# Attention FM: the head of the kernel rearranged (two fills from the given table, joins on ScalarE, both table copies stored together)

## The diff under test

The table is cut into 125 runs of 100 rows instead of 128 runs of 96 with a tail, so the separate tail goes. ScalarE instead of VectorE joins the columns. Each joined piece is stored to both copies at once. Fills 0 and 1 gather from emb_v (32 separate gathers of linear weights at the end instead of 16), fills from 2 on from both copies. In fills 0 and 1 a gather waits for the fourth before it; later ones do not wait so. The vectors at_b, p and at_h are loaded as rows and turned on TensorE. VectorE instead of ScalarE copies the first rows to V. The Gram products of fill 1 move behind round 5 of that fill.

```diff
-RUN = VOCAB // 128 // 4 * 4
-PIECES = 4
-PIECE = RUN // PIECES
-MAIN = 128 * RUN
-TAIL_RUN = 4
-PLAIN_FILLS = 1
-TAIL = (VOCAB - MAIN) // TAIL_RUN
-COPIES, SPREAD_FROM = 2, 4
+RUN, PIECES = 100, 4
+PIECE, SPAN = RUN // PIECES, VOCAB // RUN
+PLAIN_FILLS = 2
+COPIES = 2
-LANES, IN_FLIGHT, HELD_FILLS = 4, 3, 4
+LANES, HELD_FILLS = 4, 2
...
         def store_piece(eng, n, k):
-            eng.dma_start(piece(copy(n), k), joined[:, k * PIECE:(k + 1) * PIECE, :]).then_inc(table_stored[n], 16)
+            eng.dma_start(piece(copy(n), k), joined[:, k * PIECE:(k + 1) * PIECE, :]).then_inc(table_stored, 16)
...
-            sp.dma_start(tail[:, :, 1:1 + EMB], last_rows(emb_v)).then_inc(tail_loaded, 16)
-            sp.wait_ge(w1_joined, 4)
+            sp.dma_start(w0_sb[:, :], w0.to_broadcast([QUARTERS, 1])).then_inc(w0_loaded, 16)
+            sp.wait_ge(w1_joined, 2)
             for k in range(PIECES):
                 sp.wait_ge(rows_joined[k], 1)
-                store_piece(sp, 0, k)
-            sp.wait_ge(tail_loaded, 16)
-            store_tail(sp, 0)
-            sp.wait_ge(table_stored[0], 16 * (PIECES + 1))
-            for k in range(PIECES):
-                store_piece(sp, 1, k)
-            store_tail(sp, 1)
+                for n in range(COPIES):
+                    store_piece(sp, n, k)
...
-                            if held and n >= IN_FLIGHT:
-                                pool.wait_ge(rows_landed[(n - IN_FLIGHT) % LANES], 16 * ((n - IN_FLIGHT) // LANES + 1))
+                            if held and n >= LANES:
+                                pool.wait_ge(rows_landed[n % LANES], 16 * (n // LANES))
...
-            pool.wait_ge(idx_ready, 4)
-            pool.wait_ge(table_stored[0], 16 * (PIECES + 1))
+            pool.wait_ge(idx_ready, 2)
             gather(1)
+            pool.wait_ge(spread_ready, 1)
+            pool.wait_ge(table_stored, 16 * COPIES * PIECES)
             pool.wait_ge(first_turned, 2)
             gather(2)
             for t in range(3, FILLS):
-                if t == SPREAD_FROM:
-                    pool.wait_ge(spread_ready, 1)
-                    pool.wait_ge(table_stored[1], 16 * (PIECES + 1))
                 pool.wait_ge(rows_turned, t - 2)
...
-            for k in range(PIECES):
-                dve.wait_ge(raw_loaded[k], 16)
-                r0, r1 = k * PIECE, (k + 1) * PIECE
-                nc.vector.tensor_copy(joined[:, r0:r1, 1:1 + EMB], raw[:, r0:r1, :]).then_inc(rows_joined[k], 1)
+            dve.wait_ge(columns_ready, 1)
+            nc.vector.tensor_copy(columns[:, :], Z[:, 0, 0, 0:3]).then_inc(columns_kept, 1)
...
+            def first_keep_v(g):
+
+                dve.wait_ge(first_turned, g + 1)
+                nc.vector.tensor_copy(V[0][:, g * GROUP:(g + 1) * GROUP, :], SG[1][:, :, :]).then_inc(first_v, 1)
...
-                nc.scalar.dma_start(bias[lo:hi, :], at_b.rearrange("(h o) -> h o", o=1)).then_inc(bias_loaded, 16)
-                nc.scalar.dma_start(pcol[lo:hi, :], p).then_inc(p_loaded, 16)
-                nc.scalar.dma_start(hcol[lo:hi, :], at_h).then_inc(h_loaded, 16)
+            for n, vector in enumerate((at_b.rearrange("(o h) -> o h", o=1), p.rearrange("h o -> o h"), at_h.rearrange("h o -> o h"))):
+                for half in range(2):
+                    nc.scalar.dma_start(vectors[n:n + 1, half * 64:half * 64 + 64], vector).then_inc(vectors_loaded, 16)
...
+            act.wait_ge(w1_loaded, 16)
+            for c in (0, 1 + EMB):
+                nc.scalar.copy(joined[:, :, c], raw_w1[:, :]).then_inc(w1_joined, 1)
+            for k in range(PIECES):
+                act.wait_ge(raw_loaded[k], 16)
+                r0, r1 = k * PIECE, (k + 1) * PIECE
+                nc.scalar.copy(joined[:, r0:r1, 1:1 + EMB], raw[:, r0:r1, :]).then_inc(rows_joined[k], 1)
...
-                    if first and r == 5:
-                        grams(0, 0)
+                    if isinstance(t, int) and t <= 1 and r == 5:
+                        grams(t, parity)
...
-                    if r == ROUNDS - 1 and not last:
+                    if r == ROUNDS - 1 and not first and not last:
                         grams(t + 1, 1 - parity)
```

More of the change, by code:

```diff
@@ L129, in afm_kernel @@
         w_sb = sb("w_sb", [128, HID])
-        bias = sb("bias", [128, 1])
-        hcol = sb("hcol", [128, 1])
-        pcol = sb("pcol", [128, 1])
+        vectors = sb("vectors", [3, 128])
+        columns = sb("columns", [128, 3])
+        bias, pcol, hcol = [columns[:, n:n + 1] for n in range(3)]
         pmask = sb("pmask", [128, 2])
@@ L156, in afm_kernel @@
         copy_at = sb("copy_at", [128, 1])
[L157 to L160, removed]
+        raw_w1 = sb("raw_w1", [SPAN, RUN])
+        joined = sb("joined", [SPAN, RUN, JOINT])
         rows = [sb(f"rows{i}", [128, TILES, 2, ROW]) for i in range(2)]
@@ L168, in afm_kernel @@
         H = sb("H", [128, H_SLOTS, 2, 2 * COLS])
-        raw = H[:, RAW_SLOT:H_SLOTS, :, :].rearrange("p s h c -> p (s h c)")[:, 0:RUN * EMB].rearrange("p (r e) -> p r e", e=EMB)
+        raw = H[0:SPAN, RAW_SLOT:H_SLOTS, :, :].rearrange("p s h c -> p (s h c)")[:, 0:RUN * EMB].rearrange("p (r e) -> p r e", e=EMB)
         gram = [sb(f"gram{i}", [128, GROUP, FIELDS]) for i in range(2)]
@@ L190, in afm_kernel @@
         rows_joined = [sem(f"rows_joined{k}") for k in range(PIECES)]
-        tail_loaded = sem("tail_loaded")
         w1_joined = sem("w1_joined")
-        table_stored = [sem(f"table_stored{n}") for n in range(COPIES)]
+        table_stored = sem("table_stored")
         copy_chain = sem("copy_chain")
@@ L196, in afm_kernel @@
         w_loaded = sem("w_loaded")
-        h_loaded = sem("h_loaded")
-        p_loaded = sem("p_loaded")
-        bias_loaded = sem("bias_loaded")
+        vectors_loaded = sem("vectors_loaded")
+        columns_ready = sem("columns_ready")
+        columns_kept = sem("columns_kept")
         w0_loaded = sem("w0_loaded")
@@ L252, in piece @@
         def piece(dram, k):
-            return dram[0:MAIN, :].rearrange("(p r) k -> p r k", p=128)[:, k * PIECE:(k + 1) * PIECE, :]
-        def last_rows(dram):
-            return dram[MAIN:VOCAB, :].rearrange("(p r) k -> p r k", r=TAIL_RUN)
+            return dram.rearrange("(p r) k -> p r k", p=SPAN)[:, k * PIECE:(k + 1) * PIECE, :]
         def load_idx(eng, q):
@@ L270, in store_piece @@
         def store_piece(eng, n, k):
-            eng.dma_start(piece(copy(n), k), joined[:, k * PIECE:(k + 1) * PIECE, :]).then_inc(table_stored[n], 16)
-        def store_tail(eng, n):
-            eng.dma_start(last_rows(copy(n)), tail[:, :, :]).then_inc(table_stored[n], 16)
+            eng.dma_start(piece(copy(n), k), joined[:, k * PIECE:(k + 1) * PIECE, :]).then_inc(table_stored, 16)
         @block.sync
@@ L348, in _ @@
             for t in range(3, FILLS):
-                if t == SPREAD_FROM:
-                    pool.wait_ge(spread_ready, 1)
-                    pool.wait_ge(table_stored[1], 16 * (PIECES + 1))
                 pool.wait_ge(rows_turned, t - 2)
-                pool.wait_ge(w1_kept, 2 * (t - 1 - PLAIN_FILLS))
+                if t - 2 >= PLAIN_FILLS:
+                    pool.wait_ge(w1_kept, 2 * (t - 1 - PLAIN_FILLS))
                 gather(t, paced=True)
@@ L404, in _ @@
             dve.wait_ge(idx_ready, 4)
-            spread = joint_idx[:, :].rearrange("p (a m) -> p a m", m=NM)[:, :, SPREAD_FROM * FILL_M:NM]
+            spread = joint_idx[:, :].rearrange("p (a m) -> p a m", m=NM)[:, :, PLAIN_FILLS * FILL_M:NM]
             nc.vector.tensor_scalar(spread, spread, copy_at[:, 0:1], None, ALU.add).then_inc(spread_ready, 1)
@@ L419, in _, with loaded_consts @@
             nc.vector.tensor_scalar(upper_first[:, :], upper[:, :], first_half[:, :], None, ALU.mult).then_inc(mask_chain, 1)
[L420 to L432, removed]
+            def loaded_consts():
+                dve.wait_ge(mask_chain, 6)
+                dve.wait_ge(columns_kept, 1)
+                for half in range(2):
+                    rng = slice(64 * half, 64 * half + 64)
+                    last = nc.vector.tensor_copy(pmask[rng, half:half + 1], pcol[rng, :])
+                last.then_inc(pmask_ready, 1)
+                dve.wait_ge(score_w_cleared, 1)
+                for half in range(2):
+                    rng = slice(64 * half, 64 * half + 64)
+                    own = slice(HALF_FIELDS * half, HALF_FIELDS * half + HALF_FIELDS)
+                    last = nc.vector.tensor_scalar(score_w[rng, :, own], own_step[rng, :, own], hcol[rng, 0:1], None, ALU.mult)
+                last.then_inc(consts_ready, 1)
+            def first_keep_v(g):
+                dve.wait_ge(first_turned, g + 1)
+                nc.vector.tensor_copy(V[0][:, g * GROUP:(g + 1) * GROUP, :], SG[1][:, :, :]).then_inc(first_v, 1)
             def mask_gram(t, parity):
@@ L464, in products @@
                     if first and r in (0, STEPS // 2):
+                        first_keep_v(g)
```

(23 more changed lines are left out.)

## The computation

```python
V = emb_v[x]                                  # F=32 fields, B=2048, K=64
iu, ju = np.triu_indices(F, k=1)
VV = V[iu] * V[ju]                            # 496 pairs
hid = jax.nn.relu(jnp.einsum('pbk,kh->pbh', VV, at_w) + at_b)
score = jnp.einsum('pbh,ho->pbo', hid, at_h)
pooled = jnp.sum(VV * score, axis=0)
at_fm_score = pooled @ p
fm1 = w0 + jnp.sum(w1[x], axis=0)
prob = jax.nn.sigmoid(at_fm_score + fm1)
```

## Baseline

| what | value |
|---|---|
| time, median of 3 runs | 825.55 us (821.87 to 826.0) |
| profiled execution, its own time | 825.68 us, span in the trace 823.7 us |
| busy, share of the span | PE 93%, DVE 87%, ACT 76%, POOL 67% |
| mean granted TensorE clock | 0.987 |
| chain of waits, by engine | PE 84%, DMA 9%, POOL 4% |

### Its profile

One profiled execution on the slowest core, in us unless ns is written; L12 is line 12 of the kernel. 1 busy time (PEld: TensorE's weight loads), 2 busy tenths in 40 slices (PEclk: granted clock), 3 DMA queues, 4 the chain that ended last, 5 costly groups with the idle time before them and its releaser, 6 DMA issues.

```text
span 823.7 us, 26357 instructions
## 1 busy us (share of the span) xinstructions
PE 769.3 (93%) x10550; PEld 279.7 (34%) x10550; DVE 720.1 (87%) x1226; ACT 629.4 (76%) x674; POOL 549.3 (67%) x537
## 2 busy tenths in 40 slices
PE   0358998999999999999999999999999999999998
PEld 0123333333333333333333333333333333333332
DVE  4357988799999999999999999999999999999994
ACT  0246775888988878888888788888887888888785
POOL 5367777767766676667666766676667667766720
PEclk9969998999999999999999999999999999999999
DMA  8933241111111111111111111111111111111000
GB/s 251 244 42 25 25 24 27 26 23 24 24 22 22 19 26 22 22 24 23 22 23 19 24 23 23 24 23 22 23 20 24 22 22 26 22 22 23 12 0 2
DMA packets 20028, 27.57 MB, mean 33 GB/s; under 512 B 10025, under 2 KB 10147, under 8 KB 20003
## 3 DMA queue, kind: packets, MB, share of 16 engines
q0 software_dynamic: 16896, 17.07, 15.6%
q1 hardware_dynamic: 2165, 9.94, 3.1%
q10 hardware_dynamic: 942, 0.22, 0.1%
HBM read 20.59 MB, written 6.61 MB: 33 GB/s over the span
## 4 chain that ended last, share of the span: by engine, by line
PE 84%; DMA 9%; POOL 4%; issue 2%; ACT 1%; DVE 0%; ACTq 0%; POOLq 0%
PE Z L627 50%; PE SG L644 25%; DMA rows<-table,joint_idx 5%; PE SG L658 4%; DMA rows<-in_L_rec_emb_v_dram,idx 4%; POOL rows L328 4%; PE Z L589 4%; ACT H L562 0%; DMA idx_raw<-in_r_x_dram 0%; PE Z L722 0%; ACT pV L507 0%; PE Z L701 0%; ACT y_sb L573 0%; ACTq L261 0%; ACT w_all L514 0%
## 5 line engine op out<-in xcount | busy, mean ns | idle before, releaser
L481 DVE TENSOR_TENSOR X<-V 128x992 f32<-128x992 f32 (+15 forms) x1024 | 635.2, 691 | 31.5 <-ACT V L536 20.9
L328 POOL DMA_INDIRECT rows<-table,joint_idx x496 | 513.7, 1036 | 213.2 <-issue 138.9
L562 ACT ACTIVATE H<-Z,bias 128x992 f32<-128x992 f32 x512 | 515.7, 1093 | 109.1 <-PE Z L627 106.6
L627 PE MATMUL Z<-X,w_sb 64*64 64x496 f32 x4096 | 466.0, 590 | 5.3 <-DVE X L481 3.3
L627 PEld LDWEIGHTS Z<-X,w_sb 64*64 64x64 f32 x4096 | 146.7, 133 | 277.5 <-issue 273.7
L644 PE MATMUL SG<-H,score_w 128*32 128x496 f32 x2048 | 232.6, 583 | 0.0
L644 PEld LDWEIGHTS SG<-H,score_w 128*32 128x32 f32 x2048 | 56.8, 109 | 166.0 <-issue 92.8
L507 ACT ACTIVATE pV<-V,pmask 128x1024 f32<-128x1024 f32 x64 | 84.2, 1319 | 0.1
L451 DVE TENSOR_TENSOR prod<-SG,gram 128x496 f32<-128x496 f32 x32 | 21.6, 674 | 50.2 <-PE SG L644 50.2
L496 ACT COPY V<-Z 128x1024 f32<-128x1024 f32 x31 | 31.4, 1013 | 39.8 <-PE Z L589 39.8
L658 PEld LDWEIGHTS SG<-V,pV 128*32 128x32 f32 x4096 | 45.0, 110 | 24.9 <-issue 19.7
(11 more groups left out here) (50 smaller groups left out, 47.6 us busy)
## 6 DMA issues: line engine op xcount, KB each, us to landing
rows<-table,joint_idx POOLq DMA_INDIRECT x496
table<-joined SPq DMA_DIRECT2D x8, 792.0 KB
H<-in_L_rec_emb_v_dram SPq DMA_DIRECT2D x4, 768.0 KB, 8.1
rows<-in_L_rec_emb_v_dram,idx POOLq DMA_INDIRECT x16
w_all<-in_L_rec_w_dram,idx POOLq DMA_INDIRECT x16
idx_raw<-in_r_x_dram SPq DMA_DIRECT2D x2, 64.0 KB, 2.0
idx_raw<-in_r_x_dram ACTq DMA_DIRECT2D x2, 64.0 KB, 2.3
table<-tail SPq DMA_DIRECT2D x2, 54.7 KB
```

The costliest lines, as they stand in the source:

```text
L328: pool.indirect_dma_start(out=rows[t % 2][:, g * FILL_M + m, half, c0:c1], out_offset=None, in_=source, in_offset=bass.IndirectOffsetOnAxi ...
L481: last_one = nc.vector.tensor_tensor(xo, vj, vi, ALU.mult)
L562: nc.scalar.activation(H[:, s % H_SLOTS, :, COLS * g:COLS * g + COLS], Z[:, z_slot(t, r), :, 0:COLS], ACT.Relu, bias=bias[:, 0:1]).then_in ...
L627: done = nc.tensor.matmul(Z[64 * par:64 * par + 64, z_slot(t, r), half, 0:COLS], w_sb[k, :], X[k, s % X_SLOTS, par, GROUP * g:GROUP * g + ...
```

## Forecast, written ahead of the run

It took TensorE to bound the kernel after about 138 us, and TensorE's waits for gathered rows before that. The sum 2.5 + 3.1 + 2.5 - 1, about 7 us less, gave 818.0 us, range 811.5 to 825.0.

## Measured

New time over old: 1.0202, so slower.

| | before | changed kernel |
|---|---|---|
| median of the timed runs | 826.01 us (10 runs, 821.05 to 828.44) | 842.8 us (9 runs, 840.43 to 844.75) |
| ratio to before | 1 | 1.0202, 95% interval 1.0176 to 1.0228 |
| span of the profiled execution | 823.7 us | 840.9 us |
| mean granted TensorE clock | 0.987 | 0.978 |

What follows compares the result with a forecast made beforehand.

Steps and rivals of the forecast that it cites:

- the bulk bytes stay the same: Head, loads and stores of the table: the change leaves the bytes moved unchanged; no time was put on it.
- its sum: Whole kernel: 2.5 + 3.1 + 2.5 - 1, about 7 us less, the 1 being slack that stays.
- the stores start some 3 us sooner: Head: the change was to start the table's stores some 3 us sooner.
- The turn of fill 1: Head: fill 1 was to start, and its turn on TensorE to come, 2 to 3 us sooner.
- The 48 gathers of fills 2 to 4: Fills 2 to 4: gathers from the spread copies at about 1.28 us each, 61 us instead of 68.
- The 3.1 us wait ahead of the turn of fill 4: TensorE's wait before the turn at 138.06: can go, with smaller waits of about 2.5 us together.
- The fourth gather in flight: Fills 0 and 1: gathers under the bulk bytes were expected to gain little from a fourth lane.
- The rival that the forecast named: Head: both copies stored without pause starve plain gathers; fill 1's turn at about 75, total 828 us; no separate chance.
- The linear weights at the end: End of kernel: sixteen more gathers should still be done before TensorE asks for them.

## Afterwards

### Why the prediction was wrong

The forecast was 818 us, about 7 us faster; measured were 842.8 us, 17 us slower. The step that failed is "the bulk bytes stay the same", from which the forecast took that the loads and stores of the table would last no longer than before, so that its sum has no term for fill 2's wait for the table. The bytes stay, the rate does not: that wait took 34.5 us on GpSimd and 27.1 us on TensorE. Nor did the stores start some 3 us sooner, as the forecast had it: the first went out at 16.77 us, against 16.25 us before. With the transfers cut into 112 and 13 partitions it went out at 10.91 us.

**The main cause: 125 partitions instead of 128.** With the table cut into 125 runs of 100 rows, each load and store has 125 partitions and runs on five of the sixteen DMA engines: between 60 and 90 us, with the stores nearly alone, their queue was busy for 30.8% of sixteen engines and moved 3.74 MB, 125 GB/s, against some 250 GB/s in the head before. The table was thus complete only at about 90 us, GpSimd stood idle for 34.5 us ahead of the first gather from it, and TensorE 27.1 us ahead of the turn of fill 2. Three runs show that it is this, and not the rest of the change, that costs the time: with the same transfers cut into 112 and 13 partitions the changed kernel took 819.5 us instead of 842.8; cut into 115 and 10, it stayed at 841.7; and the kernel before with only the 125 runs put in took 849.2 us instead of 826.2. How many engines a transfer takes is read from the busy share of its queue; the engines one by one were not looked at.

**How it could have been read ahead.** The diff named the number (128 runs to 125), and it put a wait for the stores of both copies ahead of fill 2. Before, no gather had waited for the stores: the first copy had landed by 31.12 us, and what released the first gather from the table, at 44.61 us, was a plain gather. So the rows of before could not show what slower stores would cost. What the forecast lacked was the question whether a transfer's shape sets its rate. The Trainium skill has the rule in "DMA: Bandwidth & Descriptors", in the section "Why a DMA increments its semaphore by 16 and not by 1": the largest number up to 16 that divides the outermost dimension, and 125 is five times twenty-five. The runs agree with it: 115, which is five times twenty-three, was as slow as 125, and 112, seven times sixteen, was fast. Apart from 128 and these, no number of partitions was run in a large transfer.

**With wide transfers the forecast's total came out, but partly by luck.** The kernel with the cut at 112, which is the change without its narrow transfers, took 819.48 us, 0.9916 times the time before (0.9892 to 0.994), 6.75 us less where about 7 were forecast. The parts differ from the forecast's. The turn of fill 1 came 1.4 us sooner (68.59 instead of 69.97 us) where 2 to 3 were forecast. The 48 gathers of fills 2 to 4 took 62.4 us (from the start of the first at 64.17 to that of the last at 126.55) where 61 were forecast and 68 measured before; that is 1.30 us each, where the forecast had 1.28, a figure that stands in none of its rows. The 3.1 us wait ahead of the turn of fill 4 was gone, but that turn came only 4.4 us sooner, where the whole sum of 7 should have been won by then. What the forecast did not have made up for it: 2.75 us came from TensorE's clock. After the 3.1 us wait the turn and the 48 matmuls behind it had taken 1.97 and 7.28 us before, with a granted clock of 0.90 from 140 to 160 us, and took 1.09 and 5.41 us without the wait. At the turn of fill 5 the lead was 7.6 us (157.22 instead of 164.86); the spans differ by 6.4, and two more slow passes of the Gram products, 0.7 us each and told below, fit the rest. The fourth gather in flight seems to have gained little while the stores ran at full rate, as forecast: the second half of fill 0 was turned at 45.25 us, against 46.67 us before; no run changed it alone.

**The rival that the forecast named was the wrong one.** It held that both copies stored without a pause would starve the plain gathers and cost up to 828 us. In the changed kernel the plain gathers did better than before: the second half of fill 0 was turned at 40.08 us instead of 46.67, fill 1 at 62.82 instead of 69.97. With the transfers cut at 112, both copies stored without a pause at the full rate, fill 1 was turned at 68.59 us, not at the 75 that this rival asked for. What starved in the changed kernel were the gathers from the table, for want of a table.

**What the wait cost beyond its length.** After it TensorE's granted clock was 0.53 from 90 to 100 us and 0.55 from 100 to 120 us, about the lower of its two levels (1.2 of 2.4 GHz), with TensorE idle from 86 us on; the turn of fill 2 and the 32 matmuls behind it took 1.94 and 5.11 us, where before they took 1.06 and 3.56, so 2.4 us more.

**The linear weights at the end were in time, but not quite free.** In the changed kernel the last of the 32 separate gathers is issued at 825.29 us, and TensorE multiplies the linear weights at 835.22 us, right behind its last scores: as forecast, TensorE does not wait for them. But they last long enough to run beside the last pass of the Gram products, which took 2.03 us; before, the gathers were over by then and the pass took 1.30 us. From the turn of the last fill to the end of the span the changed kernel took 0.7 us longer (45.5 instead of 44.8 us). The pass before, and then in the changed kernel:

```profile
793.93 1.30 PE L658 MATMUL SG<-V,pV 128*32 128x32 f32 x128
...
810.41 2.03 PE L633 MATMUL SG<-V,pV 128*32 128x32 f32 x128
```

The same holds in all five traces: from 240 us on, each of the 26 passes that had a gather issued in it took 2.00 to 2.05 us, and the others took 1.30 us. The kernel before has four such passes there, the changed kernel and the one with the cut at 112 have six.

### What to carry to other kernels

When a change alters the number of partitions of a transfer, ask first on how many DMA engines it will run: the busy share of its queue times sixteen tells it. Here a share that stood near 5/16 while stores were waiting meant that engines were left out, not that memory was slow: cut into 112 and 13 partitions, the same transfers ran at about twice the rate. A tiling that comes out even (125 times 100, no tail) can be the worse one; the odd rest can go into a second transfer, as 112 and 13 partitions did here. And "the same bytes" is not the same time: for each wait that a change rests on, put a rate from a row beside the bytes, and check that the new shape keeps it.

### What the runs showed of the hardware

Beside narrow transfers the plain gathers got on faster. While loads and stores ran on five engines, all 32 plain gathers of the changed kernel were issued by 57 us and the second half of fill 0 was turned 5 us sooner than with wide transfers (40.08 against 45.25 us with the transfers cut into 112 and 13 partitions), although the same bytes were still to come. That the gathers found the other engines free would explain it; it was not read engine by engine. It did not hold for every gather: with three gathers in flight beside the narrow stores of the second copy, the kernel before with 125 runs had GpSimd wait 3.70 us for one to land.

Issuing can block. The eight stores of the changed kernel, on five engines and with both copies queued one behind the other, took 0.27 to 12.12 us each to issue, and SyncE's queue was taken for 46.86 us. The eight of the kernel before with 125 runs, on five engines too but with the second copy held back until the first had landed, took 0.25 to 1.29 us each, and the sixteen of 112 and 13 partitions 0.31 to 1.41 us.

A gather issued by GpSimd during a pass of the Gram products (128 small matmuls) went with a longer pass in every trace, 2.0 instead of 1.30 us. Why is not shown.
